# Token blends from an in-place PSUM difference in a fused decoder block

## The chip, the cores and the metric

The kernel runs on one core of one Trainium2 chip. The metric is the time of one execution on the device, in microseconds (us). The engines are TensorE (PE, with its weight loads PEld), VectorE (DVE), ScalarE (ACT), GpSimd (POOL) and SyncE (SP); each works through its own queue in order and waits on semaphores where it needs another's result. PSUM has eight banks of 128 x 512 f32.

## The reference, cut to what matters

Four sequences (B = 4) of 512 tokens with 256 features go through a gated linear attention, a cross attention and a channel mix, each followed by a layer norm. The change touches the channel mix, which blends each token with the one before it:

```
x = _layernorm(x + _L0_attn_ref(x, ...))                 # x1
x = _layernorm(x + _L0_xattn_ref(x, ctx_1024, ...))      # x2
x_prev = concat([zeros((B, 1, C)), x[:, :-1, :]], axis=1)
xr = mu_r * x + (1.0 - mu_r) * x_prev
xk = mu_k * x + (1.0 - mu_k) * x_prev
r = sigmoid(xr @ W_r);  k = xk @ W_k
out = r * (square(relu(k)) @ W_v)
x = _layernorm(x + out)
```

## The kernel before

The four sequences run as a pipeline. In step s (0 to 5) the attention of sequence s (called b) is computed while sequence s + 2 (r) is projected and scanned, sequence s + 1 (o) has its gated attention finished and its x1, K and Q made, and sequence s - 1 (f) has its cross attention closed and its channel mix made. A step has 16 parts n (key tiles), each of four quarters i, written (n, i); "quarter 6.2" is (6, 2), and the number of a quarter is 4n + i. Every engine walks through the same quarters and in each runs the pieces of the stages in an order that is written out by hand: for PE, score tile, projecting, gated_end, feed_forward, maximum tiles (`max_tile`, dealt out by MAXIMA), and in quarter n.1 the row of values of part n - 1; for ACT, projecting, feed_forward, gated_end, then the exp of the score tile; for DVE, feed_forward, gated_end, projecting (scans, by SCANS), then the reductions of the maximum tiles.

PSUM banks are dealt out by tables. Score tiles alternate in banks 5 and 6, pv (values) is in 7, maximum tiles are in 3 and 4 and in the spare banks that `max_banks` allows in a given quarter, always in the one that was used longest ago. SIDE_USES (FIRST_USES in step 0, THIRD_USES in step 2) give the bank of every other product and the quarter in which its place is counted. `number_uses` numbers the uses of each bank; PE waits with `free_for` until the use before has been read, and readers release a bank with `emptied`.

The lines at hand. The finished x2 of sequence f is transposed by PE (line 707) into t0 (bank 2, quarter 5.3) and t1 (bank 0, quarter 6.0). ACT copies both to x2T in SBUF in quarters 6.0 and 6.1 (line 1247), shifted by one token, and so releases the banks. DVE subtracts x2T[1:] - x2T[:S] into xk in quarter 6.2 (line 1681), makes xr in quarter 6.3 and xk in place in quarter 7.2 (line 1688, one instruction per half of the features). PE needs xr for r0 in quarter 8.0 (line 699) and xk for f0 in quarter 9.0 (line 677). Around this, for sequence o, x1 is transposed (line 707) into gt0 (bank 1) and gt1 (bank 2), ACT copies them to x1T (line 1210), Q0 (bank 0) and Q1 (bank 1) are computed (line 677) and copied by ACT (line 1231). Those products are made in quarters 6.1 to 7.1 for o = 2 (step 1) and a quarter later otherwise. In step 1 ACT also writes the decay of sequence 3 into bank 2 in quarter 7.0 (line 1162), and DVE's first scan (line 1628, quarter 7.1) reads it. r0 takes bank 0 and r1 bank 1. In step 3 there is no o and no r. The last sequence (f = 3) goes through a tail of its own, in halves.

The blends of f = 0, 1 and 2 are in steps 1, 2 and 3.

Of the kernel before, what the change touches and what calls it, by code (L numbers as in the profile page):

```python
# [5 lines left out]
ALU = mybir.AluOpType  # L6
ACT = mybir.ActivationFunctionType
# [5 lines left out]
B, S, D = 4, 512, 256  # L13
H = 16
DK, DV = 8, 16
HD = 16
ND = D // P
# [23 lines left out]
LAST = B - 1  # L41
# [3 lines left out]
def stages(s):  # L45
# [13 lines left out]
}  # L59

# [3 lines left out]
              (13, 1): ("gv0", "next", 0), (15, 0): ("gv1", "next", 1)}  # L64

THIRD_USES = {**{at: use for at, use in SIDE_USES.items() if use[0] not in ("gt0", "gt1", "Q0", "Q1")},
              (6, 2): ("gt0", "o", 1), (6, 3): ("gt1", "o", 2), (7, 1): ("Q0", "o", 0), (7, 2): ("Q1", "o", 1)}

GATE_SLOT = 10
DECAY_SLOT = (7, 0)  # L70
# [87 lines left out]
def max_banks(s, quarter):  # L158

    spare = []  # L160
    if s == 0 and quarter <= 4:
        spare += [1, 2]
    if s == 0 and 36 <= quarter <= 38:
        spare += [0, 1]
    if s == 0 and 46 <= quarter <= 54 or s == 1 and (54 <= quarter <= 55 or quarter > 58):
        spare.append(1)
    if s == 2 and 13 <= quarter <= 20 or s == 3 and (quarter <= 10 or 13 <= quarter <= 20):
        spare.append(0)
    if s == 2 and quarter >= 28 or s == 3 and (13 <= quarter <= 21 or 26 <= quarter):
        spare.append(2)  # L170
    return [3, 4] + spare

# [71 lines left out]
def count(per, b, n):  # L244


    return b * per + (n + FIRST)


def build(nc, t):  # L250
    ctx = ExitStack()
    with ctx:
# [5 lines left out]
        def sem(name, before=0):  # L258

            counting.append((ctx.enter_context(nc.semaphore(name)), FIRST + before))  # L260
            return counting[-1][0]
# [26 lines left out]
        mur = sb("mur", [P, ND])  # L288
        muk = sb("muk", [P, ND])
# [22 lines left out]
        x1T = sb("x1T", [P, ND, S])  # L312

        full32 = sb("full32", [P, ND, S])
# [15 lines left out]
        x2T = sb("x2T", [P, ND, S + 1])  # L330
# [43 lines left out]
        Q_in = [sem(f"Q_in{g}") for g in range(NG)]  # L374
        m_step = sem("m_step", 3); m_parts = sem("m_parts", 1); m_in = sem("m_in")
        pv_done = sem("pv_done"); d_sh = sem("d_sh"); d_ln = sem("d_ln"); d_inv = sem("d_inv"); normal = sem("normal"); dense = [sem(f"dense{g}") for g in range(NG)]
        x2_done = sem("x2_done"); mix_p = sem("mix_p"); mix_done = sem("mix_done")
        r_abs = sem("r_abs"); r_exp = sem("r_exp"); r_ln = sem("r_ln"); r_ls = sem("r_ls"); r_sig = sem("r_sig")
        ka2 = sem("ka2"); f_mul = sem("f_mul"); x3_done = sem("x3_done"); o_out = sem("o_out")
        l_ln = sem("l_ln"); l_rs = sem("l_rs")  # L380
# [17 lines left out]
        def full_of(name, b):  # L398
            bank, _, signal = USES.get((name, b), (0, 0, 0))
            return full[bank], signal + FIRST  # L400
# [5 lines left out]
        def read(name, b):  # L406
            bank, use, _ = USES[name, b]
            return free[bank], use + FIRST
# [7 lines left out]
        def emptied(name, b=None):  # L416
            return free[bank_of(name, b)]

        def bank(name, b=None):

            return banks[bank_of(name, b)]
# [672 lines left out]
        def _(act):  # L1094
# [39 lines left out]
            def projecting(r, at):  # L1134
# [21 lines left out]
                if at == (6, 0):  # L1156
                    act.wait_ge(kz_exp, count(1, r, 1))
                    act.activation(ab[:, 0, :], ab[:, 0, :], ACT.Ln, bias=one[:, :]).then_inc(kz_ln, 1)
                if at == DECAY_SLOT:
                    act.wait_ge(kz_ls, count(1, r, 1))  # L1160
                    act.wait_ge(*free_for("decay", r))
                    act.activation(bank("decay", r)[:, :], ab[:, 0, :], ACT.Exp, scale=1.0 / 16.0).then_inc(filled("decay", r), 1)  # L1162
# [23 lines left out]
            def gated_end(o, at):  # L1186
# [16 lines left out]
                    act.wait_ge(*read("var", o))  # L1203
                    act.activation(rsd, rsd, ACT.Exp, scale=-0.5).then_inc(o_rs, 1)
                for m in range(ND):
                    if at != ((6, 3) if o == 1 else (6, 2 + m) if o == 2 else (6 + m, 3 - 3 * m)):
                        continue
                    act.wait_ge(*full_of(f"gt{m}", o))
                    act.wait_ge(*full_of("y1", o - 2))
                    act.activation(x1T[:, m, :], bank(f"gt{m}")[:, :], ACT.Copy).then_inc(emptied(f"gt{m}"), 1)  # L1210
                if o == 1:
                    second_batch(at)
                    return
# [13 lines left out]
                if at in (((7, 1), (7, 2)) if o == 2 else ((7, 2), (7, 3))):  # L1227
                    m = at[1] - (1 if o == 2 else 2)
                    act.wait_ge(*full_of(f"Q{m}", o))
                    act.wait_ge(K_lo, count(1, o, 1))  # L1230
                    act.activation(full32[:, m, :], bank(f"Q{m}")[:, :], ACT.Copy,
                                   scale=float(HD) ** -0.5).then_inc(emptied(f"Q{m}"), 1)
                if at == ((7, 2) if o == 2 else (7, 3)):
                    act.wait_ge(*read("Q0", o))
                    act.wait_ge(*read("Q1", o))
# [6 lines left out]
            def feed_forward(f, at):  # L1242
                if at in ((6, 0), (6, 1)):
                    m = at[1]
                    act.wait_ge(*full_of(f"t{m}", f))
                    act.wait_ge(mix_done, count(2, f, 0))
                    act.activation(x2T[:, m, 1:S + 1], bank(f"t{m}")[:, :], ACT.Copy).then_inc(emptied(f"t{m}"), 1)
                if at in ((8, 1), (8, 3)):
                    m = at[1] // 2
                    act.wait_ge(*full_of(f"r{m}", f))  # L1250
# [305 lines left out]
        def _(dve):  # L1556
# [104 lines left out]
            def feed_forward(f, at):  # L1661
# [10 lines left out]
                if at in ((4, 1), (4, 2)):  # L1672
                    dve.wait_ge(*full_of("t1", f - 1))
                    dve.wait_ge(x3_done, count(NT, f, 0))
                    norm(1, xb, x2, x2_done, f, ((0, 1), (2, 3))[at[1] - 1])
                if at == (6, 2):
                    dve.wait_ge(*read("t0", f))
                    dve.wait_ge(*read("t1", f))
                    dve.wait_ge(*full_of("f1", f - 1))
                    dve.wait_ge(*full_of("var", f + 2))  # L1680
                    dve.tensor_tensor(xk[:, :, :], x2T[:, :, 1:S + 1], x2T[:, :, 0:S], ALU.subtract).then_inc(mix_p, 1)
                if at in ((6, 3), (7, 2)):

                    mu, dst = ((mur, xr), (muk, xk))[at[0] - 6]
                    dve.wait_ge(mix_p, count(1, f, 1))
                    dve.wait_ge(*full_of("r1", f - 1))
                    for m in range(ND):
                        ins = dve.scalar_tensor_tensor(dst[:, m, :], xk[:, m, :], mu[:, m:m + 1], x2T[:, m, 0:S],
                                                       ALU.mult, ALU.add)
                    ins.then_inc(mix_done, 1)  # L1690
                if at == (9, 0) and f:
                    dve.wait_ge(*read("r0", f))
                    dve.wait_ge(*read("r1", f))
# [62 lines left out]
            def tail():  # L1756
# [31 lines left out]

                def mix_half(mu, dst, h):
                    at = h * D  # L1790
                    dve.wait_ge(mix_p, count(1, LAST, h + 1))
                    dve.wait_ge(*full_of("r1", LAST - 1))
                    for m in range(ND):
                        ins = dve.scalar_tensor_tensor(dst[:, m, at:at + D], xk[:, m, at:at + D], mu[:, m:m + 1],
                                                       x2T[:, m, at:at + D], ALU.mult, ALU.add)
                    ins.then_inc(mix_done, 1)
# [406 lines left out]
```

## Time and profile before

| | |
|---|---|
| median of 3 runs | 486.69 us (486.49 to 487.29) |
| profiled execution | 486.61 us, span 484.6 us |
| PE busy | 441.2 us (91%) |
| DVE busy | 378.1 us (78%) |
| ACT busy | 285.5 us (59%) |
| POOL busy | 227.7 us (47%) |
| chain that ended last, by engine | PE 56%, DVE 24%, ACT 8%, issue 7% |

The profile is of one execution. Busy times are sums over the span. TensorE's granted clock was 0.998 of 2.4 GHz in the mean. The chain is followed back from the last instruction, at each step to what released it.

### The profile page before, as it was taken

Reading aid. Unit: us, or ns where it says so; the run is one execution under the profiler, and the core shown is the slowest. Engines: PE = TensorE matmul, PEld = TensorE weight load, DVE = VectorE, ACT = ScalarE, POOL = GpSimd, SP = SyncE. Lnnn points to the kernel's source line nnn. Section 1 sums busy time; section 2 is a strip of 40 time slices with the busy share of each in tenths; the row PEclk is TensorE's granted clock in tenths of the full one; section 3 lists DMA queues with packets and bytes.
Section 4 is the critical chain, followed back from the end, with each engine's and each line's share of the span. In section 5 each row is a group of like instructions: output and inputs, shape, how many; then the busy total and the mean of one; then the engine's idle time right before and its main releaser. Section 6 shows DMA issues by size and latency. Waiting matters only on the chain.

```text
span 484.6 us, 6354 instructions
## 1 busy us (share of the span) xinstructions
PE 441.2 (91%) x1968; PEld 187.8 (39%) x1968; DVE 378.1 (78%) x640; ACT 285.5 (59%) x512; POOL 227.7 (47%) x226
## 2 busy tenths in 40 slices
PE   8999999899989899999989999998999988899994
PEld 3433543234332224353343323543433432334563
DVE  2889997967789896587998898599858589854475
ACT  4244463354577666644877766546686644777543
POOL 5577897651279984521689874424022011020100
PEclk9999999999999999999999999999999999999999
DMA  6746656444955405028924204220243310000101
GB/s 202 280 125 175 169 135 178 116 82 113 232 135 151 122 13 163 14 67 198 226 66 119 69 1 119 78 77 3 65 111 76 79 54 2 2 0 2 43 2 43
DMA packets 26513, 47.33 MB, mean 98 GB/s; under 512 B 5457, under 2 KB 16369, under 8 KB 26481
## 3 DMA queue, kind: packets, MB, share of 16 engines
q1 hardware_dynamic: 24512, 44.05, 34.5%
q10 hardware_dynamic: 1968, 2.88, 2.2%
q8 instruction: 16, 0.26, 0.2%
q14 instruction: 17, 0.13, 0.1%
HBM read 35.19 MB, written 9.96 MB: 93 GB/s over the span
## 4 chain that ended last, share of the span: by engine, by line
PE 56%; DVE 24%; ACT 8%; issue 7%; POOL 2%; ACTq 1%; DMA 1%; DVEq 0%; SPq 0%; POOLq 0%
PE bank L677 16%; PE bank L699 11%; DVE MX L1730 10%; PE bank L760 7%; PE bank L746 6%; PE bank L737 5%; ACT PT L1299 4%; PE bank L850 3%; PE bank L717 2%; DVE W L1628 2%; DVE st L1601 1%; PE bank L984 1%; PE bank L993 1%; DVE den L1750 1%; DVE W L1873 1%
## 5 line engine op out<-in xcount | busy, mean ns | idle before, releaser
L1730 DVE TENSOR_REDUCE MX<-bank 128x1 f32<-128x512 f32 x256 | 166.1, 680 | 63.4 <-PE bank L737 59.8
L1299 ACT ACTIVATE PT<-bank 128x512 f32<-128x512 f32 x256 | 144.5, 597 | 86.8 <-PE bank L746 82.2
L737 PE MATMUL bank<-KS,QS 96*128 96x512 bf16 x240 | 87.5, 382 | 17.4 <-DVE MX L1730 16.6
L746 PE MATMUL bank<-QS,KS 99*128 99x512 bf16 x256 | 94.1, 383 | 8.6 <-ACT PT L1299 7.3
L2058 POOL TENSOR_TENSOR W<-qT,W 128x512 f32<-128x512 f32 x48 | 63.2, 1320 | 20.7 <-DVE W L1628 9.6
L760 PE MATMUL bank<-PT,Vs 128*32 128x512 f32 x512 | 68.2, 604 | 2.8 <-ACT PT L1299 2.8
L746 PEld LDWEIGHTS bank<-QS,KS 99*128 99x128 bf16 x256 | 24.0, 97 | 95.8 <-issue 55.9
L737 PEld LDWEIGHTS bank<-KS,QS 96*128 96x128 bf16 x240 | 23.4, 97 | 63.4 <-DVE MX L1730 39.9
L2047 POOL TENSOR_TENSOR W<-kT,W 128x512 f32<-128x512 f32 x32 | 41.6, 1300 | 6.7 <-ACT kT L1147 6.7
L1628 DVE TENSOR_TENSOR_SCAN W<-bank,W 128x512 f32<-128x512 f32 x32 | 38.7, 1210 | 0.3 <-ACT bank L1162 0.3
L1873 DVE TENSOR_TENSOR_SCAN W<-bank,W 128x512 f32<-128x512 f32 x32 | 37.9, 1207 | 0.2 <-POOL W L2105 0.2
L2092 POOL TENSOR_TENSOR MP<-MX,zero 128x16 bf16<-128x16 f32 x15 | 3.6, 240 | 52.3 <-issue 33.1
L2058 POOL TENSOR_TENSOR W<-xr,W 128x512 f32<-128x512 f32 x16 | 21.3, 1336 | 9.6 <-DVE W L1873 9.6
L2025 POOL TENSOR_TENSOR rs<-mv,eps 128x4 f32<-128x4 f32 x9 | 1.8, 202 | 47.8 <-DVE mv L1607 47.8
L760 PEld LDWEIGHTS bank<-PT,Vs 128*32 128x32 f32 x512 | 10.2, 107 | 27.1 <-issue 23.6
L2031 POOL TENSOR_TENSOR OT<-OT,den 128x512 f32<-128x512 f32 x9 | 12.3, 1361 | 17.7 <-ACT den L1331 17.7
L2105 POOL TENSOR_TENSOR W<-xr,W 128x512 f32<-128x512 f32 x16 | 20.3, 1275 | 0.1
L993 PE MATMUL bank<-identb 128*128 128x512 bf16 x72 | 19.3, 379 | 0.1
L2038 POOL TENSOR_TENSOR ka<-ka 128x512 f32<-128x512 f32 x4 | 4.2, 1040 | 30.9 <-DVE ka L1701 19.1
L717 PE MATMUL bank<-W,hsel 128*32 128x512 f32 x128 | 17.0, 605 | 0.8 <-POOL W L2058 0.7
L699 PE MATMUL bank<-wo,oS 128*128 128x256 f32 x64 | 15.1, 380 | 0.4 <-DVE oS L1897 0.4
L699 PE MATMUL bank<-fwr,xr 128*128 128x256 f32 x64 | 15.2, 380 | 0.1
(233 smaller groups left out, 730.5 us busy)
## 6 DMA issues: line engine op xcount, KB each, us to landing
W<-v_rows SPq DMA_DIRECT2D x20, 512.0 KB, 8.9
k_parts<-parts SPq DMA_DIRECT2D x24, 128.0 KB, 2.4
KS<-k_parts SPq DMA_DIRECT2D x16, 192.0 KB, 3.5
q_parts<-parts SPq DMA_DIRECT2D x24, 128.0 KB, 2.3
QS<-q_parts SPq DMA_DIRECT2D x16, 192.0 KB, 3.6
cT<-in_cT SPq DMA_DIRECT2D x4, 512.0 KB, 4.3
xtok<-in_x SPq DMA_DIRECT2D x4, 512.0 KB, 6.6
W<-v_rows ACTq DMA_DIRECT2D x4, 512.0 KB, 5.9
```

Of the source, the lines that this page charges most:

```text
L677: ins = pe.matmul(out, w_of(k), x_of(k), start=(k == 0), stop=(k == ND - 1))
L699: ins = pe.matmul(bank(name, b)[:, half * D:(half + 1) * D], x[:, k, tt * P:(tt + 1) * P], w[:, k, :], start=(k == 0), stop=(k == tiles - 1))
L717: ins = pe.matmul(bank(f"o{g}", a)[32 * j:32 * j + 32, :], hsel[:, i, :], W[:, 4 * q + j, :], start=(i == 0), stop=(i == 1))
L737: pe.matmul(bank(n, b)[:, :], QS[0:NS, h, i * P:(i + 1) * P], KS[0:NS, h, :], start=True, stop=True).then_inc(filled(n, b), 1)
L746: pe.matmul(bank(name, b)[:, :], KS[0:NR, h, kt * P:(kt + 1) * P], QS[0:NR, h, :], start=True, stop=True).then_inc(filled(name, b), 1)
L760: ins = pe.matmul(bank(f"pv{g}")[32 * j:32 * j + 32, :], Vs[:, kt, 4 * g + j, :], PT[:, n % 2, j, :], start=(kt == 0), stop=(kt == NT - 1))
L1299: act.activation(PT[:, n % 2, j, :], bank(name, b)[:, :], ACT.Exp).then_inc(emptied(name, b), 1)
L1628: dve.tensor_tensor_scan(W[:, e, :], bank("decay", r)[:, :], W[:, e, :], 0.0, ALU.mult, ALU.add).then_inc(s_done, 1)
L1730: dve.tensor_reduce(MX[:, NT * h + i:NT * h + i + 1], bank(n, b)[:, :], AX.X, ALU.max).then_inc(emptied(n, b), 1)
L1873: dve.tensor_tensor_scan(W[:, e, :], bank("decay", r)[:, :], W[:, e, :], 0.0, ALU.mult, ALU.add).then_inc(s_done, 1)
L2047: pool.tensor_tensor(W[:, e, :], kT[:, :], W[:, e, :], ALU.mult).then_inc(u_pool, 1)
L2058: pool.tensor_tensor(W[:, e, :], qT1 if r == 1 else qT[:, :], W[:, e, :], ALU.mult).then_inc(p_done, 1)
```

## The change

The difference is no longer written to xk in SBUF. DVE subtracts x2T[0:S] in place from t0 and t1 in their PSUM banks (two instructions, each as soon as its half of x2T is copied), and both blends read the difference from there. t0 and t1 are released by the xk blend, not by ACT's copy, which has a semaphore of its own (x2T_in). xk is made in quarter 7.0, and for f = 2 in 7.2 as before; DVE waits for its two last instructions before it counts the blend as done. Since banks 2 and 0 are held longer, in steps 1 and 2 gt1 goes into bank 1 behind gt0, Q0 into bank 1 and Q1 into bank 0; ACT's copies of gt0 and gt1 come in quarters 6.1 and 6.3 for o = 2 and in 6.2 and 7.0 for o = 3; the decay of sequence 3 comes in quarter 7.1; and bank 2 isn't given to maximum tiles in quarters 28 and 29 of step 2, and 21 and 26 to 30 of step 3. The tail's count of differences follows (two for each sequence).

```diff
@@ SIDE_USES, THIRD_USES
-    (6, 0): ("t1", "f", 0), (6, 1): ("gt0", "o", 1), (6, 2): ("gt1", "o", 2),
-    (7, 0): ("Q0", "o", 0), (7, 1): ("Q1", "o", 1), (8, 0): ("r0", "f", 0), (8, 2): ("r1", "f", 1),
+    (6, 0): ("t1", "f", 0), (6, 1): ("gt0", "o", 1), (6, 2): ("gt1", "o", 1),
+    (7, 0): ("Q0", "o", 1), (7, 1): ("Q1", "o", 0), (8, 0): ("r0", "f", 0), (8, 2): ("r1", "f", 1),
...
-              (6, 2): ("gt0", "o", 1), (6, 3): ("gt1", "o", 2), (7, 1): ("Q0", "o", 0), (7, 2): ("Q1", "o", 1)}
+              (6, 2): ("gt0", "o", 1), (6, 3): ("gt1", "o", 1), (7, 1): ("Q0", "o", 1), (7, 2): ("Q1", "o", 0)}
@@ max_banks
-    if s == 2 and quarter >= 28 or s == 3 and (13 <= quarter <= 21 or 26 <= quarter):
+    if s == 2 and quarter >= 30 or s == 3 and (13 <= quarter <= 20 or 31 <= quarter):
         spare.append(2)
@@ scalar
-                if at == DECAY_SLOT:
+                if at == (DECAY_SLOT if r == 2 else (7, 1)):
...
-                    if at != ((6, 3) if o == 1 else (6, 2 + m) if o == 2 else (6 + m, 3 - 3 * m)):
+                    if at != ((6, 3) if o == 1 else (6, 1 + 2 * m) if o == 2 else (6 + m, 2 - 2 * m)):
                         continue
...
-                    act.activation(x2T[:, m, 1:S + 1], bank(f"t{m}")[:, :], ACT.Copy).then_inc(emptied(f"t{m}"), 1)
+                    act.activation(x2T[:, m, 1:S + 1], bank(f"t{m}")[:, :], ACT.Copy).then_inc(x2T_in, 1)
@@ vector
                 if at == (6, 2):
+                    for m in range(ND):
+                        dve.wait_ge(x2T_in, count(2, f, m + 1))
+                        dve.tensor_tensor(bank(f"t{m}")[:, :], bank(f"t{m}")[:, :], x2T[:, m, 0:S], ALU.subtract).then_inc(mix_p, 1)
+                if at == (6, 3):
+                    dve.wait_ge(mix_p, count(2, f, 2))
+                    dve.wait_ge(*full_of("r1", f - 1))
+                    for m in range(ND):
+                        ins = dve.scalar_tensor_tensor(xr[:, m, :], bank(f"t{m}")[:, :], mur[:, m:m + 1], x2T[:, m, 0:S],
+                                                       ALU.mult, ALU.add)
+                    ins.then_inc(mix_done, 1)
+                if at == ((7, 2) if f == LAST - 1 else (7, 0)):
+                    dve.wait_ge(*full_of("f1", f - 1))
+                    dve.wait_ge(*full_of("var", f + 2))
+                    for m in range(ND):
+                        dve.scalar_tensor_tensor(xk[:, m, :], bank(f"t{m}")[:, :], muk[:, m:m + 1], x2T[:, m, 0:S],
+                                                 ALU.mult, ALU.add).then_inc(emptied(f"t{m}"), 1)
                     dve.wait_ge(*read("t0", f))
                     dve.wait_ge(*read("t1", f))
-                    dve.wait_ge(*full_of("f1", f - 1))
-                    dve.wait_ge(*full_of("var", f + 2))
-                    dve.tensor_tensor(xk[:, :, :], x2T[:, :, 1:S + 1], x2T[:, :, 0:S], ALU.subtract).then_inc(mix_p, 1)
-                if at in ((6, 3), (7, 2)):
-
-                    mu, dst = ((mur, xr), (muk, xk))[at[0] - 6]
-                    dve.wait_ge(mix_p, count(1, f, 1))
-                    dve.wait_ge(*full_of("r1", f - 1))
-                    for m in range(ND):
-                        ins = dve.scalar_tensor_tensor(dst[:, m, :], xk[:, m, :], mu[:, m:m + 1], x2T[:, m, 0:S],
-                                                       ALU.mult, ALU.add)
-                    ins.then_inc(mix_done, 1)
+                    dve.sem_inc(mix_done, 1)
...
-                    dve.wait_ge(mix_p, count(1, LAST, h + 1))
+                    dve.wait_ge(mix_p, count(2, LAST, h + 1))
```

## Rows read from the trace of the kernel before

**Rows 1.** Waits of PE: instruction and what it waited for, total us, times, longest.

```profile
PE bank L737 <- DVE MX L1730: 16.6, 32, 1.5
```

**Rows 2.** DVE by line and shape: output, inputs, count, busy us, mean ns, idle before.

```profile
L1628 DVE TENSOR_TENSOR_SCAN W<-bank,W 128x512 f32<-128x512 f32 x32 | 38.7, 1210 | 0.3 <-ACT bank L1162 0.3
...
L1688 DVE SCALAR_TENSOR_TENSOR xr<-xk,mur,x2T 128x512 f32<-128x512 f32 x6 | 8.7, 1495 | 0.0
...
L1582 DVE SCALAR_TENSOR_TENSOR bank<-bank,parts 128x512 f32<-128x512 f32 x8 | 5.5, 690 | 0.3 <-ACT parts L1103 0.2
...
L1786 DVE TENSOR_TENSOR xk<-x2T 128x512 f32<-128x512 f32 x2 | 1.4, 686 | 0.4 <-ACT x2T L1345 0.4
```

**Rows 3.** Timeline of DVE, first blend: start us, us, instruction, count, idle before.

```profile
233.16 0.68 DVE L1730 TENSOR_REDUCE MX<-bank 128x1 f32<-128x512 f32 x1
...
235.80 3.40 DVE L1688 SCALAR_TENSOR_TENSOR xr<-xk,mur,x2T 128x512 f32<-128x512 f32 x2
239.13 1.27 DVE L1730 TENSOR_REDUCE MX<-bank 128x1 f32<-128x512 f32 x2
...
242.04 2.84 DVE L1688 SCALAR_TENSOR_TENSOR xk<-xk,muk,x2T 128x512 f32<-128x512 f32 x2
```

**Rows 4.** Timeline of DVE, second blend.

```profile
336.64 3.92 DVE L1688 SCALAR_TENSOR_TENSOR xr<-xk,mur,x2T 128x512 f32<-128x512 f32 x2
```

**Rows 5.** Timeline of DVE, third blend.

```profile
416.77 1.23 DVE L1681 TENSOR_TENSOR xk<-x2T 128x1024 f32<-128x1024 f32 x1 [1.24 <-ACT x2T L1247]
...
418.51 1.41 DVE L1688 SCALAR_TENSOR_TENSOR xr<-xk,mur,x2T 128x512 f32<-128x512 f32 x2
```

**Rows 6.** Timeline of POOL, first and third blend.

```profile
238.61 2.80 POOL L2080 TENSOR_TENSOR x1b<-x1b,xbo 128x1024 f32<-128x1024 f32 x1
...
430.12 1.04 POOL L2038 TENSOR_TENSOR ka<-ka 128x512 f32<-128x512 f32 x1 [19.07 <-DVE ka L1701]
```

**Rows 7.** Timeline of PE, first blend (L707 gt1, L677 Q1).

```profile
233.94 0.60 PE L707 MATMUL bank<-ident,x1b 128*128 128x128 f32 x4
...
236.66 0.39 PE L746 MATMUL bank<-QS,KS 99*128 99x512 bf16 x1 [0.33 <-ACT PT L1299]
...
239.21 1.88 PE L677 MATMUL bank<-x1T,xwq 128*128 128x512 f32 x4
...
250.57 0.39 PE L737 MATMUL bank<-KS,QS 96*128 96x512 bf16 x1 [1.05 <-DVE MX L1730]
```

**Rows 8.** Timeline of ACT, first blend.

```profile
233.37 0.60 ACT L1247 ACTIVATE x2T<-bank 128x512 f32<-128x512 f32 x1
```

**Rows 9.** Timeline of PE, second blend (gt0, Q0, r0, a later maximum tile).

```profile
334.75 0.60 PE L707 MATMUL bank<-ident,x1b 128*128 128x128 f32 x4
...
337.44 1.88 PE L677 MATMUL bank<-x1T,xwq 128*128 128x512 f32 x4
...
343.07 1.89 PE L699 MATMUL bank<-fwr,xr 128*128 128x256 f32 x8
...
359.83 0.39 PE L737 MATMUL bank<-KS,QS 96*128 96x512 bf16 x1 [1.00 <-DVE MX L1730]
```

**Rows 10.** Timeline of ACT, second blend (copy of Q1).

```profile
342.61 0.60 ACT L1231 ACTIVATE full<-bank 128x512 f32<-128x512 f32 x1 [1.12 <-PE bank L677]
```

**Rows 11.** Timeline of PE, third blend and after (maximum tile of 7.1, r0, values).

```profile
418.65 0.39 PE L737 MATMUL bank<-KS,QS 96*128 96x512 bf16 x1
...
421.35 1.89 PE L699 MATMUL bank<-fwr,xr 128*128 128x256 f32 x8
...
434.46 1.06 PE L760 MATMUL bank<-PT,Vs 128*32 128x512 f32 x8 [0.80 <-ACT PT L1299]
```

**Rows 12.** Timeline of ACT, third blend and after.

```profile
416.07 0.60 ACT L1247 ACTIVATE x2T<-bank 128x512 f32<-128x512 f32 x1
...
420.39 1.75 ACT L1299 ACTIVATE PT<-bank 128x512 f32<-128x512 f32 x3 [1.01 <-PE bank L746]
...
431.11 0.60 ACT L1299 ACTIVATE PT<-bank 128x512 f32<-128x512 f32 x1 [0.94 <-PE bank L746]
```

More of the change, by code:

```diff
@@ L376, in build @@
         pv_done = sem("pv_done"); d_sh = sem("d_sh"); d_ln = sem("d_ln"); d_inv = sem("d_inv"); normal = sem("normal"); dense = [sem(f"dense{g}") for g in range(NG)]
-        x2_done = sem("x2_done"); mix_p = sem("mix_p"); mix_done = sem("mix_done")
+        x2_done = sem("x2_done"); x2T_in = sem("x2T_in"); mix_p = sem("mix_p"); mix_done = sem("mix_done")
         r_abs = sem("r_abs"); r_exp = sem("r_exp"); r_ln = sem("r_ln"); r_ls = sem("r_ls"); r_sig = sem("r_sig")
@@ L1209, in gated_end @@
                     act.wait_ge(*full_of("y1", o - 2))
-                    act.activation(x1T[:, m, :], bank(f"gt{m}")[:, :], ACT.Copy).then_inc(emptied(f"gt{m}"), 1)
+                    act.activation(x1T[:, m, :], bank(f"gt{m}", o)[:, :], ACT.Copy).then_inc(emptied(f"gt{m}", o), 1)
                 if o == 1:
@@ L1230, in gated_end @@
                     act.wait_ge(K_lo, count(1, o, 1))
-                    act.activation(full32[:, m, :], bank(f"Q{m}")[:, :], ACT.Copy,
-                                   scale=float(HD) ** -0.5).then_inc(emptied(f"Q{m}"), 1)
+                    act.activation(full32[:, m, :], bank(f"Q{m}", o)[:, :], ACT.Copy,
+                                   scale=float(HD) ** -0.5).then_inc(emptied(f"Q{m}", o), 1)
                 if at == ((7, 2) if o == 2 else (7, 3)):
```

## Prediction

> **What bounds the kernel now.** I first read who waited for whom on TensorE (PE): of its idle time, the matmuls that make row maxima (line 737) waited 16.6 us in 32 places for the VectorE (DVE) reductions that empty their banks [rows 1]. TensorE is otherwise back to back, so the time is TensorE's work plus those places. A change on DVE is worth something only where a maximum tile, or another PE instruction, waits for DVE; and a PSUM bank that is held longer costs something where PE comes to that bank first. So the change has to be read at the three places where a blend is made: I call them first, second and third blend (f = 0, 1, 2, at about 234, 335 and 417 us).
>
> Grouping DVE's instructions by line and shape shows what stands out: an xr blend of 128x512 takes 1495 ns in the mean, where a difference of the same size between two SBUF tensors in the tail takes 686 ns [rows 2]. The timelines say when. The first xr pair takes 3.40 us and the first xk pair 2.84 us [rows 3], the second xr pair 3.92 us [rows 4], but the third xr pair 1.41 us [rows 5]. In the first blend GpSimd (POOL) runs beside them; its x1b addition takes 2.80 us [rows 6]. At the third, POOL is idle for 19 us until 430.12 [rows 6]. The stretched instructions read two tensors from SBUF; the scans of line 1628, which run beside POOL all through this stage and read a bank and one SBUF tensor, keep to 1210 ns in 32 calls [rows 2].
>
> **What the change does to DVE's own work.** The difference becomes two 128x512 instructions, with PSUM as output and one input. The nearest row is line 1582, bank<-bank,parts: 690 ns [rows 2]. Consecutive DVE instructions start about 0.08 us before the one before has ended (two reductions take 1.27 us [rows 3], so one each 0.6 us). So the pair takes 1.3 us where the one instruction took 1.23 us: +0.1 us in each blend. A blend with its difference in PSUM has one SBUF tensor input. I price a pair at the third blend's undisturbed 1.41 us [rows 5]. Bounds: 1.3 us (two of the 690 ns) and, if the new form is stretched as well, 3.4 us; I take 1.4, because the scans of line 1628, with the same kinds of operands, are not stretched. DVE's work falls by 3.40 + 2.84 - 2 x 1.4 - 0.1 = 3.3 us in the first blend, by 3.92 - 1.4 - 0.1 = 2.4 us in the second and by nothing in the third.
>
> **First blend.** The gain: PE waits 1.05 us at 250.57 for a reduction [rows 7]. DVE's timeline has no pause from 234 us to there; with 3.3 us less in front of it that reduction is ready in time. From an undisturbed spacing of 0.22 us the wait is worth up to 1.2 us.
>
> The cost: t1 stays in bank 0 until the xk blend has read it, and Q1 is now to go into bank 0. In DVE's order: the reduction of 233.16 is through at 233.8 [rows 3]; the second x2T half is there at 233.37 + 0.60 = 233.97 [rows 8]; both differences to 235.1; the reduction of quarter 6.2, whose matmul is now 0.5 us later (next sentence), to 236.0; xr 1.4 to 237.3; two reductions 1.2 to 238.5; xk 1.4 to 239.9. Both x1T transposes now use bank 1, so the second, at 233.94 [rows 7], waits for the copy of the first, which ScalarE (ACT) can make only after its x2T copy: from 233.85 to 234.45. Those 0.5 us are covered by the 0.33 us wait at 236.66 [rows 7] and the gap ahead of Q0; if that cover were gone, they would cost 0.5. Q1, which was at 239.21 [rows 7], starts at 239.95: +0.74 us, on PE's path, and everything behind it (copy, parts, r0) moves with it. Bounds 0 and 1.2 us, by how far DVE's order slips. The decay exp waits in quarter 7.1 for t0's release at about 239.2, takes about the 0.6 us of the x2T copy [rows 8], and is ready at 239.9, when DVE comes to its first scan. Queued behind it on ACT are the Q0 copy and an exp; neither is awaited by PE before 242. The wait that DVE itself makes for its last two blends before it raises the semaphore costs one drain of about 0.1 us, in the shadow of that decay. Net of the first blend: -1.22 + 0.74 = -0.5 us.
>
> **Second blend.** DVE gains 2.4 us, but PE never waits for DVE from 337 to 359.83 [rows 9]: the lead runs out into DVE idle time, worth 0. Costs: the first transpose starts at 334.75 and takes 0.60; its copy, 0.6, then frees bank 1 at 336.0; the second transpose ends at 336.65, ACT finishes an exp and copies it until 337.5, and Q0, at 337.44 [rows 9], starts 0.15 us later. Then r0, at 343.07 [rows 9], takes bank 0, which held Q0 and now holds Q1: its copy starts at 342.61 and takes 0.60 [rows 10], so with the 0.15 it is through at 343.36, and r0 at 343.4, 0.3 us late in all. Bounds 0 and 0.5. The wait at 359.83 follows the sigmoid's logarithm, which moves with PE, so it gives nothing back. Net +0.3 us.
>
> **Third blend.** Nothing is stretched, so nothing is gained, but bank 2 is no longer a third maximum bank from quarter 6.2 to 7.2: t0 is in it until xk, which for this sequence stays in quarter 7.2. With two banks, the maximum tile of quarter 7.1, at 418.65 [rows 11], must wait until the first tile of quarter 6.3 is reduced, and that stands behind xr in DVE's order: x2T's second half ends at 416.07 + 0.60 = 416.67 [rows 12], second difference 0.65, reduction 0.6, xr 1.33, reduction 0.65: 419.95. PE goes on at 420.0 instead of 418.65: 1.35 us late. Behind that matmul in PE's queue are a row of values and the scores of 7.2, for which ACT already waited 1.01 us at 420.39 [rows 12]: PE leads here, so the delay is on the path; r0, at 421.35 [rows 11], comes at about 422.6: +1.27 us. Bounds: 0.9 us (DVE a little quicker, the smaller ACT waits absorb some) and 1.5. The wait of 0.80 us at 434.46 [rows 11] is for exps whose scores PE issues itself, so it moves along rather than taking it up.
>
> **The sum.** The profiled execution is 486.61 us (span 484.6 and 2.0 around it), 0.08 under the median of 486.69. 486.61 - 0.5 + 0.3 + 1.27 = 487.7 us. Bounds of the three terms (-1.2 to 0, 0 to 0.5, 0.9 to 1.5) give 486.3 to 488.6. The tail's only edit is a count that it waits for: 0.
>
> **Rivals.** (1) The new waits are cheap: Q1 comes to a free bank because DVE gets through its list 0.7 us sooner, and the second blend costs nothing. For it: ACT and DVE have 0.2 to 0.4 us gaps that I may have counted too fully. Against: six DVE instructions in a fixed order with durations known to a few per cent. Then -1.2 + 0 + 1.27: 486.7 us, no change. (2) Not slower but faster: the third blend's delay is given back in the ACT-bound stretch from 434 to 441 us, where PE waits 0.80 us at 434.46 [rows 11] and again shortly after. It decides at the exps ahead of 434.46: if ACT's list there starts on time although PE is 1.27 us late, the late PE just finds them ready. With the first blend's gain in full that is -1.2 + 0.3 + 0: 485.7 us. Against it: ACT itself waited 0.94 us for PE's scores until 431.11 [rows 12], so its list would start late as well. (3) The change doesn't do what it says: blends with a PSUM input are stretched beside POOL all the same. Then Q1 waits for 2 us of longer xr and 1.4 us of longer xk: +4.1 instead of +0.74, while the wait at 250.57 is merely moved: 490 us or more. Against: line 1628. (4) Each new instruction is a tenth dearer (0.07 us) than line 1582: the six ahead of Q1 add 0.4 us there and the four ahead of the tile of quarter 7.1 add 0.25: 488.3 us. Against: 690 ns with a bank as output and one input stand beside 686 ns with SBUF tensors alone [rows 2].
>
> For rival 4 speaks the page "VectorE: DVE Perf Modes" of the Trainium skill (section on the TRN2 errata): its table gives an instruction that reads PSUM 120 fixed cycles and one that reads SBUF 58, which I estimate at 65 ns; these rows show 4 ns.
>
> **How the numbers follow.** About 0.2% (1 us) is what a measurement can tell from no change: below 485.7 faster, above 487.7 slower. Forecast with its own range of 487.1 to 488.4: 0.52, of which 0.2 lies under 487.7; rival 1: 0.21; rival 2: 0.15; rival 3: 0.05; rival 4: 0.07. Faster 0.15, same 0.41, slower 0.44. The range leaves out half of rival 2, rival 3 and little else: 485.7 to 488.8.
>
> **What would show it.** Right: xr and xk pairs near 1.4 us in all three blends; no wait for a reduction near 250; Q1 preceded by a wait for DVE's xk of about 0.7 us; a wait of about 1.3 us ahead of the maximum tile of 7.1 in the third blend. Wrong: pairs above 2 us beside POOL; no wait ahead of that tile of quarter 7.1; a wait at 434 that has shrunk by as much as PE is late.

## Result: slower than forecast, and the profile after

The changed kernel took 491.09 us in the median of six executions (489.44 to 491.36), the kernel before 486.74 us beside it: ratio 1.0068, interval 1.0053 to 1.0083. The forecast was 487.7 us with a range up to 488.8, so the time lies above the range. Two of the six executions are at 489.4 to 489.5 us and four at 491.1 to 491.4 us; what lies between them is the stretch of lower clock shown below, and the profiled execution (491.06 us, span 489.1) has it.

VectorE did what was forecast. Its timeline after the change, first, second and third blend (start us, us, line, instruction, count, idle before):

```profile
235.60 1.29 DVE L1679 TENSOR_TENSOR bank<-bank,x2T 128x512 f32<-128x512 f32 x2
...
237.87 1.40 DVE L1684 SCALAR_TENSOR_TENSOR xr<-bank,mur,x2T 128x512 f32<-128x512 f32 x2
...
240.38 1.40 DVE L1691 SCALAR_TENSOR_TENSOR xk<-bank,muk,x2T 128x512 f32<-128x512 f32 x2
...
338.51 1.40 DVE L1684 SCALAR_TENSOR_TENSOR xr<-bank,mur,x2T 128x512 f32<-128x512 f32 x2
...
420.19 1.40 DVE L1684 SCALAR_TENSOR_TENSOR xr<-bank,mur,x2T 128x512 f32<-128x512 f32 x2
```

Pairs that took 3.40, 2.84 and 3.92 us [rows 3, 4] take 1.40 us, beside GpSimd as well as without it. GpSimd's x1b, 2.80 us before [rows 6], gains too. Its timeline after:

```profile
240.49 2.37 POOL L2085 TENSOR_TENSOR x1b<-x1b,xbo 128x1024 f32<-128x1024 f32 x1
```

The page "SBUF — State Buffer" of the Trainium skill (section "Who interferes with whom") says that VectorE and GpSimd share one pair of SBUF ports, held by one of them at a time; these two shortenings agree with it.

TensorE's timeline after, in the three blends:

```profile
236.35 0.66 PE L707 MATMUL bank<-ident,x1b 128*128 128x128 f32 x4 [0.40 <-ACT x1T L1210]
...
239.08 1.96 PE L677 MATMUL bank<-x1T,xwq 128*128 128x512 f32 x4 [0.19 <-ACT x1T L1210]
...
241.84 1.99 PE L677 MATMUL bank<-x1T,xwq 128*128 128x512 f32 x4 [0.58 <-DVE xk L1691]
...
256.54 0.39 PE L746 MATMUL bank<-QS,KS 99*128 99x512 bf16 x1 [0.39 <-ACT PT L1299]
...
337.85 0.66 PE L707 MATMUL bank<-ident,x1b 128*128 128x128 f32 x4 [0.25 <-ACT x1T L1210]
...
345.39 1.97 PE L699 MATMUL bank<-fwr,xr 128*128 128x256 f32 x8
...
422.25 0.39 PE L737 MATMUL bank<-KS,QS 96*128 96x512 bf16 x1 [1.09 <-DVE MX L1735]
...
438.05 1.07 PE L760 MATMUL bank<-PT,Vs 128*32 128x512 f32 x8 [0.80 <-ACT PT L1299]
```

The wait of 1.05 us at 250.57 [rows 7] is gone. In its place stand one for the copy of the first transpose (0.40), one for xk ahead of Q1 (0.58), one for ScalarE's exps at 256.54 (0.39), and, in the third blend, the forecast one ahead of the maximum tile of 7.1 (1.09). The wait of 0.80 us at 434.46 [rows 11] is still 0.80 at 438.05, so nothing is given back there.

The wait of 0.40 us costs nothing. Q0 (239.08 after) stood here in the kernel before:

```profile
237.20 1.95 PE L677 MATMUL bank<-x1T,xwq 128*128 128x512 f32 x4
```

TensorE is 1.85 us late at 229 us already (table below); with that taken off, Q0 comes 0.04 us late, and Q1, 239.21 before [rows 7], 0.78 us.

But the blends are under half of it. The table gives how much later the same TensorE instruction, at the time named above the column, starts than in the kernel before (us; from the start of one instruction in both timelines), and the time from the start of the last two outputs' issue to the end of the span. The kernels e1 to e12 are those of the next section.

```
                 9 us  88   171   229   264   330   411   436  | last issue to end
after            0.51 0.15  0.14  1.85  1.81  1.82  2.27  3.59 | 4.2
e1_sem           0.53 0.18  0.15  0.16  0.16  0.16  0.31  0.30 | 4.1
e2_uncounted     0.50 0.49  0.47  0.48  0.44  0.45  0.92  2.23 | 3.4
e3_two           1.48 1.85  1.87  3.57  3.54  3.54  4.02  4.01 | 4.1
e4_one           2.19 1.84  1.83  1.84  1.81  1.81  1.93  1.93 | 4.2
e5_nosem         0.02 0.11  0.10  0.11  0.08  0.09  0.55  1.87 | 3.3
e6_busy_after    0.52 0.17  0.17  0.19  0.15  0.15  0.75  2.07 | 4.2
e7_xk_early      0.01 0.02  0.00  0.01 -0.87 -0.85 -0.84 -0.84 | 3.3
e9_pool_raises   0.62 0.62  0.62  0.64  0.61  0.61  0.94  4.59 | 3.3
e12_xr_late      0.00 -0.01 -0.01 0.00 -0.03 -0.02  0.45  1.74 | 3.4
before                                                         | 3.3
```

Row "after": the start adds 0.51, of which 0.15 is left at 88 us (a wait of TensorE for VectorE there is 0.21 us, before it was 0.56); +1.70 comes between 171 and 179 us; the first blend gives -0.04, the second +0.45, the third +1.32; the end adds 0.9. That makes 0.15 + 1.70 - 0.04 + 0.45 + 1.32 + 0.9 = 4.5 us, and the spans differ by 489.1 - 484.6 = 4.5 us.

**The step at 171 us** lies in a stage that the change doesn't touch. TensorE's timeline there, before and then after:

```profile
169.46 0.39 PE L746 MATMUL bank<-QS,KS 99*128 99x512 bf16 x1 [0.82 <-ACT PT L1299]
170.53 1.95 PE L677 MATMUL bank<-xT,wv 128*128 128x512 f32 x4 [0.67 <-ACT oS L1184]
```

```profile
169.61 0.39 PE L746 MATMUL bank<-QS,KS 99*128 99x512 bf16 x1 [0.82 <-ACT PT L1299]
170.67 3.47 PE L677 MATMUL bank<-xT,wv 128*128 128x512 f32 x4 [0.67 <-ACT oS L1184]
```

The busy times of each stretch say why (stretch, us, then PE, PEld, DVE, ACT and POOL busy, granted clock, DMA share, GB/s), again before and after:

```profile
170.00:172.00 2.00, 1.47 (x4) 0.78 (x5) 2.00 (x3) 1.36 (x3) 2.00 (x3) 1.00 0.22 43
172.00:174.00 2.00, 2.00 (x13) 0.37 (x11) 1.50 (x4) 0.00 (x0) 2.00 (x2) 1.00 0.00 0
```

```profile
170.00:172.00 2.00, 1.33 (x3) 0.64 (x3) 2.00 (x4) 1.50 (x4) 2.00 (x3) 0.74 0.41 76
172.00:174.00 2.00, 2.00 (x4) 0.49 (x2) 0.39 (x1) 0.00 (x0) 2.00 (x3) 0.50 0.00 0
```

The granted clock falls to 0.50, from 2.4 to 1.2 GHz, after TensorE has stood still for 0.82 and 0.67 us. The kernel before has the same two pauses and kept 1.00 in its profile.

**The start** is the new semaphore. Each launch begins with VectorE and GpSimd raising the kernel's counted semaphores, half each, and signalling that they are done. These instructions in the trace (line, engine, count: duration ns, first and last start us), before and then after:

```profile
L430 DVEq EVENT_SEMAPHORE  x53: 21/21/21, 1.0 to 5.8; - x53
...
L431 DVEq EVENT_SEMAPHORE  x1: 21/21/21, 5.9 to 5.9; - x1
...
L1566 DVEq EVENT_SEMAPHORE  x1: 21/21/21, 6.4 to 6.4; - x1
```

```profile
L430 DVEq EVENT_SEMAPHORE  x54: 21/21/21, 1.0 to 5.9; - x54
...
L431 POOLq EVENT_SEMAPHORE  x1: 17/17/17, 4.9 to 4.9; - x1
L431 DVEq EVENT_SEMAPHORE  x1: 21/21/21, 6.4 to 6.4; - x1
...
L1566 DVEq EVENT_SEMAPHORE  x1: 21/21/21, 6.5 to 6.5; - x1
```

53 of VectorE's come at 0.09 us each, the 54th at 5.9 us as well, but the signal behind it (line 431) not before 6.4. The pause of 0.5 us is in both traces, and each time behind the 54th of these events of VectorE: in the kernel before this is the signal, and the next event (line 1566) comes at 6.4 us; after the change it is the 54th raise, and the signal itself stands behind the pause. All engines wait for the signal: in TensorE's waits after the change, the first product behind it (line 894, of two weights) stands with 1.4 us where it had 0.5.

```profile
PE bank L737 <- DVE MX L1735: 16.1, 32, 1.5
...
PE bank L894 <- DVEq L431: 1.4, 1, 1.4
```

### The profile page after: what moved, and what is told of

Its sections match the earlier page's. It is cut to its first block, busy times and chain, and to the rows that moved or that the text cites. A ratio compares the mean times of both kernels' runs of the same rounds, so it can differ in the third digit from the quotient of the medians.

```text
span 489.1 us, 6355 instructions
## 1 busy us (share of the span) xinstructions
PE 442.9 (91%) x1968; PEld 188.2 (38%) x1968; DVE 372.4 (76%) x643; ACT 285.3 (58%) x512; POOL 224.7 (46%) x226
## 4 chain that ended last, share of the span: by engine, by line
PE 58%; DVE 21%; ACT 9%; issue 7%; POOL 2%; ACTq 1%; DMA 1%; DVEq 0%; SPq 0%; POOLq 0%
PE bank L677 16%; PE bank L699 12%; DVE MX L1735 10%; PE bank L760 7%; PE bank L746 6%; PE bank L737 5%; ACT PT L1299 4%; PE bank L850 3%; PE bank L717 2%; DVE st L1601 1%; PE bank L984 1%; DVE W L1628 1%; PE bank L993 1%; DVE den L1755 1%; DVE W L1878 1%
## 5 line engine op out<-in xcount | busy, mean ns | idle before, releaser
L677 PE MATMUL bank<-x1T,xwq 128*128 128x512 f32 x32 | 15.2, 603 | 0.9 <-DVE xk L1691 0.6
```

The source lines that it names most:

```text
L677: ins = pe.matmul(out, w_of(k), x_of(k), start=(k == 0), stop=(k == ND - 1))
```

## The experiments

**The semaphore alone (e1), and the change without counting it (e2).** e1 is the kernel before with the semaphore declared and raised, and used by nothing; e2 is the changed kernel with the semaphore left out of the raising.

```diff
+x2T_in = sem("x2T_in")          # e1, on the kernel before
-x2T_in = sem("x2T_in")          # e2, on the changed kernel
+x2T_in = first_sem("x2T_in")
...
```

> The kernel before with one thing of the change only: the semaphore x2T_in is declared among those that DVE and POOL raise at the start, and nobody uses it. Theory S (the added semaphore moves the start by 0.5 us, that of everything between 90 and 170 us by 0.15 us, lengthens the end by 0.9 us, and with the shifted start the clock falls at 170 us in most executions): 487.8 us without the fall of the clock and 489.5 with it, with a granted clock of about 0.62 between 170 and 174 us in the profile. Rival B (start, clock and end come with the blends or by chance): 486.7 us, like the kernel before.

> The changed kernel, but x2T_in is not among the semaphores that are raised at the start (its counts begin at 0). Theory S, if the raising is what matters: the start is where it was before, the clock stays up at 170 us, and 488.5 to 489.5 us are left, the first from the second and third blend's waits (0.5 and 1.33 us) alone, the second with the longer end as well. Rival: the number of semaphores or chance decides, so 491 us as the changed kernel.

e1 took 488.66 us (12 executions, 487.65 to 491.29; ratio 1.0033, 1.0017 to 1.0048). Its profiled execution, at 487.65, shows no fall of the clock: 0.5 us at the start, of which 0.15 to 0.18 is left from 88 us on, 0.3 in all by 436 us, and 0.8 at the end (table). So a semaphore that nobody uses comes with 1.0 to 1.1 us here, of which 0.15 arise only behind 330 us. e2 took 488.72 us (five executions; ratio 1.0037, 1.0024 to 1.0050): the end is back at 3.4 us, and the blends come to -0.04, +0.47 and +1.31. Its start is late all the same, though SyncE's first load behind the signal is issued at 5.92 us as in the kernel before: here the twelve warm-up matmuls took 5.30 us (4.44 in the kernel before), and the product of line 894 behind them came at 6.22 (5.95) and took 0.93 us (0.71). The start thus has a variation of its own, and e2 alone doesn't tell what the raising costs there. e5 and e9 do.

**No new semaphore (e5), and the other engine raising it (e9).** In e5 ScalarE's copies raise the semaphore that the differences raise already. In e9 the 54th is raised by GpSimd, whose list ends a microsecond earlier.

```diff
-act.activation(x2T...).then_inc(x2T_in, 1)           # e5
+act.activation(x2T...).then_inc(mix_p, 1)
-dve.wait_ge(x2T_in, count(2, f, m + 1))
+dve.wait_ge(mix_p, count(4, f, 2 * m + 1))
...
```

```diff
-for s, start in counting[part::2]:                   # e9
+new = [c for c in counting if c[0] is x2T_in]
+old = [c for c in counting if c[0] is not x2T_in]
+for s, start in old[part::2] + new * part:
```

> The changed kernel without its new semaphore: ScalarE's x2T copies count on mix_p, which the differences count on already, so the blends, the banks and the order stay. Theory (three separate parts: the blends cost about +1.8 us, as -0.03, +0.47 and +1.33; the added semaphore makes the start 0.5 and the end 0.8 longer; the rest is the fall of the granted clock): start as in the kernel before (first weight product at about 7.3 us), end as before, +1.8 at the last stage, 488.5 us where the clock does not fall and 490.1 where it does. Rival (start and end grow with the blends' instructions or with the program, not with the semaphore): the first weight product at about 7.8 us again, 489.4 us without a fall.

> The changed kernel with its new semaphore raised by GpSimd at the start, not by VectorE: GpSimd's list has then 54 semaphores and VectorE's 53, as in the kernel before; all else stays. GpSimd's list ends at 4.9 us, VectorE's at 5.9 us and at 6.4 us with a 54th. Theory (the later start is VectorE's list, whose last step comes 0.5 us later when one instruction stands ahead of it): the start is signalled at 5.9 us again and the first weight product is at 7.3 us; if the longer end hangs on VectorE's list too, 488.5 us where the clock does not fall, and the clock falls no more often than in the kernel before. Rival (a counted semaphore costs this wherever it is raised): start at 6.4 us, 489.5 us, falls in half of the executions.

e5 took 488.73 us (five executions, 488.42 to 489.56; ratio 1.0035, 1.0023 to 1.0047); its first product of x (line 677) is at 7.28 us, its end is 3.3 us, its blends come to -0.03, +0.46 and +1.32. e9 took 489.58 us (six executions; ratio 1.0051, 1.0033 to 1.0070). Its signal is at 5.9 us again and its end at 3.3 us; its three lowest executions are at 488.34 to 488.92 us, those of e5. All seven profiles with 54 raises on VectorE's list have the signal at 6.4 us and an end of 4.1 or 4.2 us, and the seven without have 5.9 us and 3.3 or 3.4 us. So the signal and the end of the launch hang on VectorE's list, not on the semaphore as such: shown. What makes the pause behind the 54th event, and why the end grows with the list, no run shows.

TensorE's start follows the signal in all but two of these profiles. e9's theory had the first product of x at 7.3 us; it came at 7.88. As in e2, the twelve warm-up matmuls took 5.30 us, and the product of line 894 behind them came at 6.22 us and took 1.05.

The other half of e9's theory fell as well: three of its six executions are at 490.24 to 491.39 us, although VectorE's list has 53 again. Its profiled execution (491.32) has the fall of the clock at 420 us, which is shown below; where the other two have theirs is not known.

**Fewer blends (e3, e4).** e3 leaves the third blend as it was before, e4 changes the first one only. Both keep the semaphore.

```diff
+NEW = (0, 1)                                         # e3; (0,) in e4
-if at == (6, 2):
+if at == (6, 2) and f in NEW:
...
```

> The changed kernel with the third blend (f = 2) as before: difference in xk, t0 and t1 released by ACT's copies, bank 2 a maximum bank again. Theory W (the two-bank wait of 1.09 us ahead of the maximum tile of quarter 7.1 is on the path and nothing gives it back): 1.33 us less than the changed kernel in executions of the same clock, 489.75 with the fall at 170 us and 488.1 without. Rival (the stretch limited by ACT at 434 us would have taken the time anyway): no less than 490.7 with the fall.

> Only the first blend (f = 0) changed, the second and third as before. Theory W: 1.8 us less than the changed kernel, 489.25 with the fall of the clock and 487.6 without; what is then left against the kernel before is start, end and clock, and the first blend is worth 0.0 us (a wait of 1.05 us taken away, a wait for xk of 0.58 us, 0.40 us at the transposes and 0.2 us put in). Rival (the first blend gains the 0.5 us that the prediction gave it): 487.1 without the fall.

e3 took 488.99 us (twelve executions; ratio 1.0033, 1.0016 to 1.0051), e4 487.92 us (twelve; 1.0025, 1.0013 to 1.0037). Without the third blend's edit the 1.32 us are gone (e3: 4.02 at 411 and 4.01 at 436 us), and the first blend is worth -0.03 us in both, so theory W held and both rivals fell. Both profiles have a fall of the clock at the start (0.50 in 9 to 12 and 8 to 11 us), e3's also at 173 to 175 us: the same 1.7 us each, at places that the blends don't touch. e4 also picks up 0.28 us by 358 us, which the same code for the second blend doesn't show in e7 (0.03); that is left open.

**What the first blend could give (e7).** Only the first blend is changed, no semaphore is added, and xk stands directly behind xr, ahead of two reductions. Two idle places of TensorE, at 7 and 170 us, are filled with two matmuls each. e8 is the kernel before with these fillers alone.

```diff
-if at == ((7, 2) if f == LAST - 1 else (7, 0)):      # e7
+if f in NEW and at == (6, 3):
...
```

```diff
-IN_WAITS = {... (0, 14, 0, "maxima"): 4,             # fillers, at 170 us
+IN_WAITS = {... (0, 13, 1, "others"): 2, (0, 14, 0, "maxima"): 4,
...
```

> The kernel before with the first blend alone changed, xk put directly behind xr in quarter 6.3 ahead of two reductions, no new semaphore, and the idle-filling matmuls at 7 and 170 us. Theory (the first blend's gain of 1.2 us is eaten by the wait of Q1 for xk, 0.58, and the one for the second transpose): the wait ahead of Q1 is gone, the blend nets -0.5 to -0.6 us, the whole 486.1 us with no execution at 488. Rival (the reductions that now stand 1.4 us later let a maximum tile of quarter 6.3 or 7.0 wait): 486.7 to 487.3 us, with a new wait of 0.5 us or more for MX between 240 and 246 us.

> The kernel before with the same idle-filling matmuls at 7 and 170 us and nothing else. Theory (they take away the falls of the granted clock, which come in about 3 of 10 executions of the kernel before): all executions at 486.5 to 487.2 us, none at 488.4. Rival (the falls have nothing to do with those two places): about 3 in 10 executions still at 488.4 us.

e7 took 485.94 us (nine executions, 485.81 to 486.39; ratio 0.9979, 0.9970 to 0.9989): faster than both kernels. TensorE's timeline of e7:

```profile
234.52 0.66 PE L712 MATMUL bank<-ident,x1b 128*128 128x128 f32 x4 [0.40 <-ACT x1T L1219]
237.25 1.96 PE L682 MATMUL bank<-x1T,xwq 128*128 128x512 f32 x4 [0.19 <-ACT x1T L1219]
243.54 0.38 PE L751 MATMUL bank<-QS,KS 99*128 99x512 bf16 x1 [0.43 <-ACT PT L1308]
253.87 0.39 PE L751 MATMUL bank<-QS,KS 99*128 99x512 bf16 x1 [0.39 <-ACT PT L1308]
```

No wait for xk stands ahead of Q1, and the score tile that is at 243.49 in the kernel before is at 243.54 (in the changed kernel 246.22, with 1.84 from before the blend: +0.89). So Q1's wait cost 0.84 us with what followed from it. The blend nets -0.87 us (-0.5 to -0.6 was expected): -1.22 for the wait at 250, +0.30 for the one at 253.87, +0.05. e8 took 486.76 us (eleven executions, 486.58 to 487.18; ratio 0.9989, 0.9979 to 0.9998), none near the 488.3 to 488.6 that 5 of 21 executions of the kernel before showed beside e7 and e8. So 0.82 us of e7's lead is the blend. That the fillers hold the clock in this kernel is likely but not shown: beside e9, none of 11 executions of the kernel before, without fillers, was that long.

**The clock of the changed kernel (e6, e10, e11).** The same fillers in the changed kernel; e10 and e11 are further profiles of the same code.

> The changed kernel with TensorE kept busy in two idle places: two idle-filling matmuls of 0.2 us in the wait ahead of gv0 at 170 us, two behind the first wkg product at 7 us. They write banks that are written afresh later, so the outputs stay. Theory (TensorE's idle time ahead of gv0 makes the granted clock fall, which costs 1.65 us behind it and belongs to no step of the blends): no execution at 491.1 any more, nearly all at 489.4 to 489.6, clock 0.50 in no stretch of 170 to 174 us. Rival (the fall does not hang on these places): two thirds of the executions at 491.1 as before, the stretch of clock 0.50 still behind 171 us.

> The kernel of e6_busy_after once more, for another profile: half of its executions took 491.5 to 491.9 us at a mean granted clock of 0.988, and the profiled one was not among them. Theory (a third idle place lets the clock fall): if this execution is at 491.5, its stretch of granted clock 0.50 lies elsewhere than at 170 to 174 us or 7 to 12 us, and the stages behind it are 2 to 2.3 us late. Rival (the filled places do not hold the clock): the stretch is at one of these two. An execution at 489.5 tells nothing.

> As e10_busy_again, a third profile of the same kernel: an execution at 491.5 us shows the stretch of granted clock 0.50 outside 170 to 174 us and 7 to 12 us if a third idle place is at fault, inside them if the filling matmuls do not hold the clock; one at 489.5 us tells nothing.

The theory of e6 fell in part: 490.55 us (six executions; ratio 1.0074, 1.0053 to 1.0095), with three executions at 489.0 to 489.6 and three at 491.5 to 491.9. e10, at 492.01 us, shows where. TensorE's timeline of e10:

```profile
415.07 0.39 PE L746 MATMUL bank<-QS,KS 99*128 99x512 bf16 x1 [0.75 <-ACT PT L1303]
...
417.17 0.39 PE L746 MATMUL bank<-QS,KS 99*128 99x512 bf16 x1 [0.50 <-ACT PT L1303]
...
418.15 0.39 PE L746 MATMUL bank<-QS,KS 99*128 99x512 bf16 x1 [0.37 <-ACT PT L1303]
...
418.98 0.39 PE L737 MATMUL bank<-KS,QS 96*128 96x512 bf16 x1 [0.23 <-DVE MX L1739]
...
420.90 0.61 PE L737 MATMUL bank<-KS,QS 96*128 96x512 bf16 x1 [1.09 <-DVE MX L1739]
421.44 1.94 PE L760 MATMUL bank<-PT,Vs 128*32 128x512 f32 x8
```

The values of line 760 take 1.94 us for 1.06, and r0's matmuls 2.76 for 1.89. e9's profile has the fall at the same place. Its busy times by stretch, and those of the kernel before ahead of them:

```profile
416.00:420.00 4.00, 3.35 (x17) 0.81 (x18) 3.23 (x5) 3.33 (x7) 0.00 (x0) 1.00 0.00 0
```

```profile
416.00:420.00 4.00, 2.72 (x15) 0.44 (x7) 3.51 (x6) 3.51 (x7) 0.00 (x0) 1.00 0.01 3
420.00:424.00 4.00, 3.09 (x11) 0.59 (x12) 3.46 (x6) 0.76 (x3) 0.00 (x0) 0.50 0.00 0
```

TensorE is busy 2.72 of the 4 us, not 3.35, and the clock goes to 0.50 for over 6 us. The third blend then costs 4.59 - 0.94 = 3.65 us in e9 and 4.58 - 0.93 = 3.65 in e10, where e5 has 1.32. Of the five pauses ahead of the fall the first three are in the kernel before as well; the change adds those of 0.23 and 1.09 us, both ahead of maximum tiles, and the clock falls 0.2 us into the last one (0.99 in 419.5 to 420.0 us, 0.50 in 420.0 to 420.5). The page "TensorE: Matmul & The Clock Gate" of the Trainium skill (section "A second HAM failure mode: psum-queue depth-cycling") describes such a loss: short pauses between groups of matmuls that go round PSUM banks make the clock swing between its two levels. These rows agree with it. It doesn't come each time: e5, with the same five waits, kept 1.00 there. That the change's pauses bring the clock down is thus not shown, though the runs speak for it: the mean granted clock of 0.988 or 0.989 that e9's and e10's profiled executions have is found in three of e6's six executions and in a second one of e9's, and in none of the kernel before, whose lowest is 0.991. e11 (490.87 us) has the fall at 7 to 11 us, in spite of the filler there, which itself runs at 1.02 us for 0.60: there the filler didn't hold the clock.

**Another order in the third blend (e12).** e5 with the fillers, and xr behind the reduction of quarter 6.3.

```diff
-if at == (6, 3):
+if at == ((7, 0) if f == LAST - 1 else (6, 3)):
```

> The changed kernel without its semaphore, with the idle-filling matmuls at 7 and 170 us, and the third blend's xr put behind the reduction of quarter 6.3 (into quarter 7.0) in VectorE's order; the banks stay. Theory (in the third blend the maximum tile of 7.1 waits 1.09 us because its bank's reduction stands behind xr; TensorE's idle time there is also what lets the clock fall at 420 us): that wait is gone, the third blend costs about 0.25 us instead of 1.33, the whole 487.4 us, and no execution is 2 us longer than the others. Rival (two banks for the maxima are too few whatever the order): a later maximum tile of 7.2 or 7.3 waits as long for MX, and the whole stays at 488.5 us, with some executions at 490.8.

The rival held in the time: 488.51 us (nine executions, 488.36 to 489.09; ratio 1.0028, 1.0018 to 1.0038). TensorE's timeline of e12:

```profile
419.17 0.38 PE L737 MATMUL bank<-KS,QS 96*128 96x512 bf16 x1
...
422.27 0.39 PE L737 MATMUL bank<-KS,QS 96*128 96x512 bf16 x1 [1.19 <-DVE xk L1695]
```

The tile that waited 1.09 us no longer waits; a later one waits 1.19 us, not for a reduction, as the rival had it, but for bank 2, which xk gives back. The third blend still costs 1.29 us (table). So it is the third bank that is missing, in both of VectorE's orders; an earlier xk, which would give bank 2 back sooner, was not tried. No execution of e12 is 2 us above the others, but nine are few to say that the other order keeps the clock.

## Why the prediction was wrong, step by step

- **The premise, "TensorE is otherwise back to back": wrong.** Of the span of 484.6 us TensorE is busy for 441.2, so it is idle for 43.4, of which the waits for maxima are 16.6. Among its other waits in the kernel before are those for ScalarE's exps, 10.1 us in all:

```profile
PE bank L746 <- ACT PT L1299: 7.3, 17, 0.8
...
PE bank L760 <- ACT PT L1299: 2.8, 5, 0.9
```

- **What VectorE's instructions cost: right.** Differences 1.29 us a pair (1.3 forecast), blends 1.40 (1.4). One difference takes 693 ns; the tail's, with SBUF tensors alone, takes 690 in the same trace. Rival 3, stretched blends, and rival 4, each instruction 0.07 us dearer, fell.
- **The gain at 250.57: right in place and size.** The wait is gone, 1.22 us of it.
- **Q1's wait for xk, "+0.74": nearly right.** Q1 starts 0.78 us late. The second transpose's 0.5 us are covered, as forecast: Q0 comes 0.04 us late. Q1's own matmuls take 1.99 us for 1.88 [rows 7], so 0.89 stand at 246 us.
- **"Net of the first blend: -1.22 + 0.74 = -0.5": the first step that failed.** Measured -0.03. Beside the 0.15 of Q1, 0.30 of the gain were taken back at 256.54, where TensorE, early now, waits for ScalarE's exps; with the premise above, no step asked what is late next behind 250. e7, where Q1 doesn't wait, loses the same 0.30.
- **Second blend "+0.3": right in kind, 0.2 too low.** r0 is 0.51 to 0.52 us late in all profiles with the second blend changed. It waits for Q1's copy as forecast; but Q1 is 0.22 us late, not 0.15, and r0 starts (345.39) 0.14 us behind the end of the copy (345.25), not 0.04. At 411 us 0.33 to 0.60 are left of it; e1 and e4, with the second blend as before, drift by 0.16 and 0.12 over the same stretch.
- **Third blend "+1.27": 1.31 to 1.32 at full clock.** The mechanism holds (e3 takes it away), and in e12, with xr behind the reduction, the cost stays. Not given back at 434: right, so rival 2 fell; rival 1 fell with the waits of Q1 and r0. What was not forecast is that the clock can fall at the same wait, which then costs 3.65.
- **The sum: the second step that failed.** It had three terms and let all else stand. By the measured blends it is 486.61 - 0.03 + 0.46 + 1.32 = 488.4 us, which the lowest executions of e5 and e2 gave (488.42 and 488.39; medians 488.7). No step priced the raising of the added semaphore when a launch begins, and "the tail's only edit is a count that it waits for: 0" closed the end. Raising it costs 0.15 us at the start and 0.8 to 0.9 at the end, together 1.0 us: e1 shows it alone, e5 without it. That gives 489.4 us, the lower level of the six executions. The other 1.7 us, in the profiled execution at 171 us, are TensorE at 1.2 GHz. So the 3.4 us between the forecast and the profiled execution are 0.5 of the first blend, 0.2 of the other two, 1.0 of the semaphore and 1.7 of the clock. The signs that the prediction named for being right all came; they say nothing of the terms that it left out. Of the three other executions near 491.1 us no trace exists; in the traces of the related kernels the falls that cost time lie at 7 to 12, 171 to 176 and 420 to 427 us.
- **Open:** why the clock fell in 27 of 54 executions of the six kernels with the raised semaphore (four of six here, six of twelve in e1, three of six in e9), in 16 of 80 of the kernel before (from 0 of 11 to 8 of 29 in one series), and in none of the ten of e2 and e5, although the pauses ahead of 171 us are the same in all. The counts speak for a part of the raised semaphore in it, whichever engine raises it; no run shows how.

## What to carry to other kernels

Where a tensor is to stay longer in a PSUM bank, list who comes to that bank next on TensorE and price the shortage there before the saved VectorE time: here 5.7 us less VectorE work (busy 378.1 us before, 372.4 after) took one wait of 1.2 us away, and the waits that came in its place cost 3.0. Where a wait is taken away, ask which engine TensorE waits for next. Cost every new semaphore at the start and the end of the launch, not only where it is waited for, and reuse one that is counted already. A wait of a microsecond on TensorE that follows several shorter ones can cost more than itself: in two of the eight profiles with the third blend changed the clock fell in it.

## What was not expected of the hardware

- VectorE paused for 0.5 us behind the 54th of the events with which it begins a launch, where the others came 0.09 us apart; a 54th raise moved the signal behind that pause and made the end of the launch 0.8 to 0.9 us longer. The same raise on GpSimd did neither.
- The granted clock fell to 0.50 after pauses of 0.82 and 0.67 us, in some executions and not in others of the same code, and a fall cost 1.7 us at 171 us and 2.3 us at 420 us.
- With two matmuls in each of the pauses at 170 and 7 us, none of the 20 executions of e7 and e8 is as much as 0.7 us above its kernel's lowest; in the changed kernel (e6, e10, e11) the clock fell all the same, at 420 us and, in e11, at 7 us.
